# Top-k rounds of a routed group spread over two images, and expert weight scales taken earlier, in a fused attention and mixture-of-experts kernel

## The chip, the cores and the metric

One core of one Trainium2 chip. The metric is device time of one execution in microseconds (us), median over runs. A second number, the span, goes from the first to the last instruction of the execution that was profiled.

## What is computed

32 images. Each gives 196 patch tokens, to which 128 text tokens are joined: S = 324 tokens of width 256. A retention attention with gate follows, then a layer with 8 experts in which every expert takes its own 81 best tokens of each image (top-k over the tokens), and adds its weighted result back.

```python
h = tok(x, W_embed, b_embed, pos_embed)            # patches, 196 tokens an image
h = jnp.concatenate([h, txt], axis=1)              # 324 tokens
h = h + attn(layernorm(h), Wq, Wk, Wv, W1, W2, gn_w, gn_b)
x2 = layernorm(h)
probs = softmax(einsum('ntd,ed->nte', x2, gate_w))
g, m = top_k(probs.transpose(0, 2, 1), 81)         # per image and expert
xin = x2[batch, m]                                 # 8 experts x 81 tokens
y = gelu(einsum('nekd,edf->nekf', xin, w1)) @ w2   # f = 1024
h = h.at[batch, m].add(g[..., None] * y)
```

## The kernel before

The program is one list of steps, which `plan()` writes and every engine walks through in the same order; each engine takes from a step what is its own, and semaphores join them. An engine never passes a step that it waits in.

**Attention.** `attention_steps()` writes the front of the list. An image has the pieces ("attn", i, 0) to ("attn", i, 12), and pieces of image i+1 stand between those of image i: 0 is the embedding, 1 the turning of the first normalised rows (`xh`) and the making of `xT` and `kT` (`xT` lies in the memory of `x2T`, and bears its name in the trace), 2 the query projection and `qT`, 3 the gate (`s2`), 4 the state, 5 to 7 the scores and the retention, 8 the rows and their group norm (`rn`), 9 the turning of `rn` and `oT`, 10 the mixing product, 11 the turning of the second normalised rows (`xs`), 12 the router's scores. "norm1", "post" and "norm2" are VectorE's steps between them. A gap, a number of points, stands with each piece; an image has 42.

**Groups.** The images are routed in nine groups of 2, 4, 4, 4, 4, 4, 4, 4 and 2 images. When the last image of group g has been routed ("soft"), its top-k is found during the first image of group g+1: "turnp" turns the probabilities on TensorE, ("choose", g, -1) copies them to `val`, then come 11 rounds ("choose", g, r) on VectorE: `max`, `max_index` and `match_replace` on 32 rows of 331, eight tokens a round. "topk" packs the result (`pack`), and "index" turns `pack` on TensorE into a corner of a PSUM bank (`pa`, columns 64 on of bank 3), copies it to `idx` on VectorE, and has GpSimd fetch the rows of the first two experts. Before, three rounds stand behind piece 7, one each behind 8, 9, pieces 1 and 2 of the next image, "post" and "norm2", and the last two behind piece 4 of the next image; "index" stands behind piece 11, still in the first image.

**Experts.** `expert_steps()` makes a part for each group: 8 experts, each with "gather" (turning the fetched rows), eight "mm1" (w1, f = 0 to 7), "mm2" (w2) in four pieces, and "back" (turning the result, which GpSimd then adds to the output). `opens()` names the front step at which the next part begins: before, piece 7 of the second image of the next group. `plan()` lays the experts of a part evenly, by cost over gap points, between that step and the step that opens the next part.

**Weights.** The first group's experts (part 0) have 2 images, so 162 columns; all others of the list but the last part have 324. While part 0 runs, the float32 weights of each expert n are loaded, measured and split in two float16 halves: ("reduce", n, k) takes the largest value of half k on VectorE (line 1244), GpSimd joins the partitions, "scales" works out the scales on VectorE (lines 1255 to 1265), "hi" writes the high part on ScalarE (line 955), "lo" the low part on VectorE (line 1271); SyncE stores them and loads the next half behind "lo". Later groups load the stored halves. `prepare_steps()` hangs these steps behind expert steps:

```python
for key, step in ((("mm2", n - 2, 0, 0), ("reduce", n, 0)), (("mm2", n - 2, 1, 1), ("reduce", n, 1)),
                  (("mm1", n - 1, 3), ("scales", n)), (("mm1", n - 1, 3), ("hi", n, 0)),
```

Of the kernel before, what the change touches and what calls it, by code (L numbers as in the profile page):

```python
# [92 lines left out]
C_IDX = 64  # L93
# [19 lines left out]
def fetched(e):  # L113

    return 16 * sum(SIZES[group_of(k)] for k in range(e % 2, e + 1, 2))
# [11 lines left out]

def attention_steps():
# [3 lines left out]
    front = [(0, ("attn", 0, 0)), (0, ("norm1", 0))]  # L132
    front += [(GAP[p], ("attn", 0, p)) for p in (1, 2, 3, 4)]
    for i in range(B):
        g, s = GROUP[i]
        more = i + 1 < B
        chosen = g - 1 if s == 0 and g else None
        rounds = iter(range(ROUNDS))

        def choose(n):  # L140
            return [(0, ("choose", chosen, r)) for _, r in zip(range(n), rounds)] if chosen is not None else []

        front += [(GAP[p], ("attn", i, p)) for p in (5, 6, 7)]
        if chosen is not None:
            front += [(0, ("turnp", chosen)), (0, ("choose", chosen, -1))]
        front += choose(3) + [(GAP[8], ("attn", i, 8))] + choose(1)
        if more:
            front += [(0, ("attn", i + 1, 0))]
        front += [(GAP[9], ("attn", i, 9))] + choose(1)
        if more:  # L150
            front += [(0, ("norm1", i + 1))]
        front += [(GAP[10], ("attn", i, 10))]
        if more:
            front += [(GAP[1], ("attn", i + 1, 1))] + choose(1)
            front += [(GAP[2], ("attn", i + 1, 2))] + choose(1)
        front += [(0, ("post", i))] + choose(1)
        if more:
            front += [(GAP[3], ("attn", i + 1, 3))]
        front += [(0, ("norm2", i))] + choose(1)
        if more:  # L160
            front += [(GAP[4], ("attn", i + 1, 4))]
        front += choose(ROUNDS)
        if chosen is not None:
            front += [(0, ("topk", chosen))]
        front += [(GAP[11], ("attn", i, 11))]
        if chosen is not None:
            front += [(0, ("index", chosen))]
        front += [(GAP[12], ("attn", i, 12))]
        if i + 1 == FIRST[g + 1]:
            front += [(0, ("soft", g))]  # L170
    g = NG - 1
    front += [(GAP_ROUTE, ("turnp", g)), (0, ("choose", g, -1))]
# [1285 lines left out]
```

## Time and profile before

| what | value |
|---|---|
| runs, median of 3 | 2065.89 us (2062.64 to 2072.06) |
| profiled execution, its own time | 2061.93 us |
| its span | 2060.1 us |
| TensorE (PE) busy | 1714.7 us, 83% |
| VectorE (DVE) busy | 1292.3 us, 63% |
| ScalarE (ACT) busy | 808.1 us, 39% |
| GpSimd (POOL) busy | 759.1 us, 37% |
| granted TensorE clock, mean | 0.918 |

Busy shares are means over the whole span. The page's slices show PE at nine tenths from about the tenth slice to the end, with the granted clock at full speed, but for one slice in four or five, in which the clock and PE both fall. The work of one image, from one embedding to the next, is a good unit: the stretches below are cut there.

### The profile page before, as it was taken

The numbers are of one execution on the slowest core, as the hardware profiler recorded it, in microseconds if no ns is written. First come the engines' busy times: TensorE is split into PE (matmuls) and PEld (weight loads), VectorE is DVE, ScalarE is ACT, GpSimd is POOL, SyncE is SP. The second block draws the span as 40 slices with busy tenths as digits, with TensorE's granted clock in tenths as the row PEclk, the third lists the DMA queues.
The fourth block names the chain that finished last, engine by engine and source line by source line (L and its number), as shares of the span: only waits on it lengthen the run. The fifth ranks groups of instructions, "written<-read, shape, count | busy, mean of one in ns | idle before, by whom it ended". The sixth has DMA issues, their size and how long they took to land. (4 is left out here: it accounts for less than half of the span.)

```text
span 2060.1 us, 37991 instructions
## 1 busy us (share of the span) xinstructions
PE 1714.7 (83%) x15037; PEld 1335.9 (65%) x15037; DVE 1292.3 (63%) x3275; ACT 808.1 (39%) x1502; POOL 759.1 (37%) x598
## 2 busy tenths in 40 slices
PE   3665776759997999979997999889997999789887
PEld 2554665657775777757775777667775777566576
DVE  3667686866668565766566666756676666844422
ACT  1121434334443344434442444424443444335455
POOL 0001232135432544244432543244424543265354
PEclk8766888769998999989998999989998999899999
DMA  9765498657876778757776888757776787355575
GB/s 132 158 136 102 58 236 172 150 124 167 162 154 123 152 135 160 150 136 159 158 156 109 170 161 159 147 105 156 160 153 143 150 161 155 80 147 159 150 212 158
DMA packets 215466, 304.60 MB, mean 148 GB/s; under 512 B 60642, under 2 KB 189882, under 8 KB 196858
## 3 DMA queue, kind: packets, MB, share of 16 engines
q1 hardware_dynamic: 139186, 123.86, 37.7%
q10 hardware_dynamic: 20552, 135.65, 19.4%
q0 software_dynamic: 55552, 42.68, 13.2%
q8 instruction: 119, 1.95, 0.4%
q14 instruction: 57, 0.47, 0.1%
HBM read 242.52 MB, written 59.41 MB: 147 GB/s over the span
## 5 line engine op out<-in xcount | busy, mean ns | idle before, releaser
L764 PE MATMUL pf<-xin,wr 128*128 128x324 f16 (+1 forms) x3456 | 486.1, 289 | 72.5 <-ACT h1f L902 60.0
L1383 POOL DMA_INDIRECT out_dram<-y,slout x200 | 360.5, 1803 | 432.8 <-ACT y L930 372.4
L786 PE MATMUL pf<-h,wr 128*128 128x324 f16 (+1 forms) x3456 | 486.2, 296 | 0.0
L764 PEld LDWEIGHTS pf<-xin,wr 128*128 128x128 f16 x3456 | 311.9, 98 | 204.3 <-ACT h1f L902 81.6
L1236 DVE SCALAR_TENSOR_TENSOR h<-h1f,wsc,h 128x648 f16<-128x648 f32 (+1 forms) x288 | 243.3, 846 | 312.4 <-ACT h L910 309.8
L786 PEld LDWEIGHTS pf<-h,wr 128*128 128x128 f16 x3456 | 327.2, 102 | 115.1 <-issue 0.6
L1368 POOL DMA_INDIRECT xg<-x_split,idx x256 | 263.6, 1030 | 302.2 <-PE pf L744 146.2
L902 ACT ACTIVATE h1f<-pf,wsc 128x324 f32<-128x324 f32 (+1 forms) x576 | 276.3, 496 | 169.9 <-PE pf L764 163.7
L919 ACT COPY yT<-pf 128x324 f32<-128x324 f32 (+1 forms) x144 | 57.2, 399 | 593.0 <-PE pf L786 593.0
L565 PE MATMUL pa<-we,xt 128*98 128x256 f32 x768 | 176.3, 387 | 0.0
L910 ACT ACTIVATE h<-h1f,wsc 128x648 f16<-128x648 f32 (+1 forms) x216 | 167.5, 775 | 7.0
L565 PEld LDWEIGHTS pa<-we,xt 128*98 128x98 f32 x768 | 166.4, 245 | 2.5
L1055 DVE TENSOR_TENSOR sc<-pa,cst 98x784 f32<-98x784 f32 (+1 forms) x96 | 98.4, 1053 | 69.8 <-PE pa L628 69.8
L1352 POOL TENSOR_TENSOR kt<-xh,cst 98x512 f32<-98x512 f32 x32 | 33.8, 1057 | 266.3 <-DVE xh L995 251.9
L666 PE MATMUL pa<-w2g,oT 128*98 128x256 f32 (+1 forms) x384 | 94.1, 397 | 27.5 <-DVE oT L1118 27.5
L666 PEld LDWEIGHTS pa<-w2g,oT 128*98 128x98 f32 (+1 forms) x384 | 67.4, 181 | 49.1 <-DVE oT L1118 33.0
L608 PE MATMUL pa<-x2T,aw 128*128 128x324 f16 x384 | 65.5, 326 | 36.0 <-DVE qT L1077 36.0
L1338 POOL TENSOR_SCALAR s<-s,undo,gn 128x324 f32<-128x324 f32 x64 | 41.8, 661 | 131.8 <-DVE s L1080 122.4
L930 ACT ACTIVATE y<-pf,gs 128x256 f32<-128x256 f32 (+1 forms) x200 | 78.7, 458 | 0.7 <-PE pf L797 0.7
L608 PEld LDWEIGHTS pa<-x2T,aw 128*128 128x128 f16 x384 | 37.4, 104 | 63.1 <-DVE qT L1077 46.4
L1343 POOL TENSOR_TENSOR xhl<-xs,xhl 128x768 f16<-128x768 f32 x32 | 55.4, 1732 | 59.6 <-ACT xhl L893 52.5
L1070 DVE SCALAR_TENSOR_TENSOR x2T<-pa,x2T 128x648 f16<-128x648 f32 x32 | 26.6, 832 | 79.1 <-ACT x2T L868 79.1
(146 smaller groups left out, 2229.8 us busy)
## 6 DMA issues: line engine op xcount, KB each, us to landing
wr<-w_split ACTq DMA_DIRECT2D x128, 1024.0 KB, 6.7
xt<-in_x_dram SPq DMA_DIRECT2D x160, 196.0 KB, 6.6
xt<-in_x_dram SPq DMA_DIRECT2D x96, 189.0 KB, 12.0
w_split<-wr SPq DMA_DIRECT2D x16, 1024.0 KB, 6.2
raw<-in_L_ffn_w_dram SPq DMA_DIRECT2D x22, 512.0 KB, 9.7
xe<-in_x_dram SPq DMA_DIRECT2D x32, 196.0 KB, 9.4
out_dram<-h SPq DMA_DIRECT2D x32, 196.0 KB
x_split<-xhl SPq DMA_DIRECT2D x32, 196.0 KB
```

What stands on the lines that cost most here:

```text
L565: last = pe.matmul(pa[0:HP, 0, D * c:D * (c + 1)], patches(xt, j, c), we[:, j, :], start=j == 0, stop=j == ES - 1)
L608: last = pe.matmul(pa[:, m, 0:S], aw[:, wp, AW + m, hf, :], xT[:, xp, hf, :], start=hf == 0 and k == 0, stop=hf == DH - 1 and k == 2)
L666: last = pe.matmul(pa[0:n, bank, o:o + D], oT[:, hf, t0:t0 + n], w2g[:, hf, :], start=hf == 0, stop=hf == DH - 1)
L764: last = pe.matmul(pf[:, m % 2, 0:n], wr[:, e % 2, 0, wp, o:o + P], xin[:, e % 2, hf, xp, 0:n], start=k == 0, stop=k == 5)
L786: last = pe.matmul(pf[:, 2 + dh, 0:n], wr[:, e % 2, 1, wp, o:o + P], hidden(e)[:, hp, f, :], start=k == 0, stop=k == 3 * FO - 1)
L902: act.activation(h1f[:, m // 2 % 2, m % 2, 0:n], pf[:, m % 2, 0:n], ACT.Gelu, scale=wsc[:, e % NE, 0:1])\
L910: act.activation(hidden(e)[:, 0, f - 1:f + 1, :], h1f[:, m // 2 % 2, :, 0:n], ACT.Copy, scale=wsc[:, e % NE, 1:2]).then_inc(c_hh, 1)
L930: act.activation(y[0:n, e % 2, c, :], pf[0:n, bank, o:o + D], ACT.Copy, scale=gs[0:n, group_of(e) % 2, e % NE, c:c + 1]).then_inc(c_y, 1)
L1055: return dve.tensor_tensor(dst, src, m, ALU.mult)
L1236: dve.scalar_tensor_tensor(hidden(e)[:, 1, f - 1:f + 1, :], pair, scale, hi, ALU.mult, ALU.subtract)\
L1368: pool.indirect_dma_start(out=xg[0:CAP, e % 2, s, :], out_offset=None, in_=scr_x[g % 2][0:SIZES[g] * S], in_offset=bass.IndirectOffsetOnAx ...
L1383: pool.indirect_dma_start(out=out_rows, out_offset=bass.IndirectOffsetOnAxis(ap=slout[0:n, g % 2, e % NE, c:c + 1], axis=0), in_=y[0:n, e ...
```

## The change

Three things are altered in the list of steps, and two buffers follow.

1. **Rounds.** For the groups 1 to 6 (`calm`), eight of the 11 rounds stay in the first image of the next group (three behind piece 7, one behind 8, two behind 10, one behind piece 2 of the next image, one behind "post"), and the last three with "topk" go behind piece 7 of the second image. "index" goes behind the embedding that follows, ahead of piece 9 of that second image, and waits on TensorE for `rn` and on VectorE for the turning of `rn`. The groups 0 and 7 keep all rounds in one image, two of them elsewhere by a step. The index goes to columns that nothing else uses at that time (`C_IDX`).
2. **Parts.** The part of such a group opens at piece 12 of the second image in place of piece 7: 30 of an image's 42 points later. A third buffer of split rows (`scr_x`) lets the rows of the next group be stored meanwhile.
3. **Scales.** For the experts 2 to 7 of part 0, "reduce" of the first half stands behind `mm1` 7 of expert n-2 (it was behind its first `mm2`), "reduce" of the second half behind that first `mm2` (it was behind the last), and "scales" behind the last `mm2` of expert n-2 (it was two `mm1` further on, right ahead of "hi"). "hi" and "lo" stay.

```diff
-C_IDX = 64
+C_IDX = 3 * P
+QUICK = {"mask": 3, 8: 1, 10: 2, 2: 1, "post": 1, "norm2": 1, 4: ROUNDS}
+CALM = ({"mask": 3, 8: 1, 10: 2, 2: 1, "post": 1}, {"mask": ROUNDS})
+def calm(g):
+    return 0 < g and g + 1 < NG and SIZES[g + 1] > 2
+def rounds_behind(i, where, left):
+    if i < FIRST[1]:
+        return None, 0
+    g, s = GROUP[i][0] - 1, GROUP[i][1]
+    if calm(g):
+        n = CALM[s].get(where, 0) if s < 2 else 0
+    else:
+        n = QUICK.get(where, 0) if s == 0 else 0
+    return g, min(n, left.get(g, ROUNDS))
...
+        choose(i, "mask")
+        put(GAP[8], ("attn", i, 8), i, 8)
         if more:
-            front += [(0, ("attn", i + 1, 0))]
+            put(0, ("attn", i + 1, 0))
+        if s == 1 and calm(g - 1):
+            put(0, ("index", g - 1))
+        put(GAP[9], ("attn", i, 9))
...
-        for key, step in ((("mm2", n - 2, 0, 0), ("reduce", n, 0)), (("mm2", n - 2, 1, 1), ("reduce", n, 1)),
-                          (("mm1", n - 1, 3), ("scales", n)), (("mm1", n - 1, 3), ("hi", n, 0)),
+        for key, step in ((("mm1", n - 2, 7), ("reduce", n, 0)), (("mm2", n - 2, 0, 0), ("reduce", n, 1)),
+                          (("mm2", n - 2, 1, 1), ("scales", n)), (("mm1", n - 1, 3), ("hi", n, 0)),
...
-    return step[0] == "rest" or (step[0] == "attn" and step[2] == 7 and GROUP[step[1]][1] == 1 and GROUP[step[1]][0] > 0)
+    if step[0] != "attn" or GROUP[step[1]][0] == 0 or GROUP[step[1]][1] != 1:
+        return step[0] == "rest"
+    return step[2] == (12 if calm(GROUP[step[1]][0] - 1) else 7)
...
                 def turn_index(g):
                     pe.wait_ge(c_pick, g + 1)
-                    if g + 1 < NG:
+                    if calm(g):
+                        pe.wait_ge(c_rn, 2 * FIRST[g + 1] + 4)
+                    elif g + 1 < NG:
                         pe.wait_ge(c_x2T, FIRST[g + 1] + 1)
...
                 def index(g):
                     dve.wait_ge(m_iT, g + 1)
-                    if g + 1 < NG:
+                    if calm(g):
+                        dve.wait_ge(M_RT, FIRST[g + 1] + 2)
+                    elif g + 1 < NG:
                         dve.wait_ge(M_RTR, FIRST[g + 1] + 1)
```

TensorE around the index of group 2, before (`xs`: piece 11; `pack`: the index; lines of the kernel before):

```order
L764 MATMUL pf<-xin,wr 128x324 x12
L786 MATMUL pf<-h,wr 128x324 x12
L618 MATMUL pa<-xh,kt 128x128 x4
L574 MATMUL pa<-cst,xs 128x128 x6
L730 MATMUL pa<-cst,pack 81x32
L786 MATMUL pf<-h,wr 128x324 x12
L674 MATMUL pa<-gateT,x2T 128x8 x6
```

and now, in the second image (lines of the changed kernel: 811 is `mm1`, 833 `mm2`, 701 the rows of piece 8, 610 the embedding, 777 the index, 844 "back", 619 the turning of `rn`):

```order
L833 MATMUL pf<-h,wr 128x324 x12
L811 MATMUL pf<-xin,wr 128x324 x6
L701 MATMUL pa<-wv,rT 98x128 x4
L701 MATMUL pa<-wv,rT 128x128 x2
L610 MATMUL pa<-we,xt 98x256 x12
L777 MATMUL pa<-cst,pack 81x32
L811 MATMUL pf<-xin,wr 128x324 x6
L844 MATMUL pf<-cst,yT 128x128 x4
L844 MATMUL pf<-cst,yT 68x128 x2
L811 MATMUL pf<-xin,wr 128x324 x18
L619 MATMUL pa<-cst,sq 128x98 x2
```

The index has left the place right behind the turning of `xs`, and stands behind the embedding of the following image.

VectorE in the first image of a group, from `xh` ("norm1") to the second making of `xT` and `kT`, before:

```order
L995 TENSOR_SCALAR xh<-h,mv,rs 128x256 x3
L1070 SCALAR_TENSOR_TENSOR x2T<-pa,x2T 128x648
L1072 TENSOR_TENSOR kT<-pa,cst 128x648
L1184 MAX top<-val 32x8
L1186 MAX_INDEX topi<-top,val 32x8
L1187 MATCH_REPLACE val<-top,val 32x331
```

and now (1281 and 1285 are an expert's split, 1272 the copies of gathered rows, 1117 and 1119 `xT` and `kT`):

```order
L1281 TENSOR_SCALAR h<-h1f,wsc 128x648
L1285 SCALAR_TENSOR_TENSOR h<-h1f,wsc,h 128x648 x2
L1231 MAX top<-val 32x8
L1233 MAX_INDEX topi<-top,val 32x8
L1234 MATCH_REPLACE val<-top,val 32x331
L1231 MAX top<-val 32x8
L1233 MAX_INDEX topi<-top,val 32x8
L1234 MATCH_REPLACE val<-top,val 32x331
L1272 COPY xin<-pf 128x648 x2
L1117 SCALAR_TENSOR_TENSOR x2T<-pa,x2T 128x648
L1119 TENSOR_TENSOR kT<-pa,cst 128x648
```

Two rounds, three instructions of an expert's split and two copies now stand between `xh` and `xT`, where nothing stood.

VectorE at the scales of an expert of part 0, before (1255 to 1265 are the scales, 1118 is `oT`):

```order
L1244 TENSOR_REDUCE am<-raw 128x1
L1236 SCALAR_TENSOR_TENSOR h<-h1f,wsc,h 128x324
L1255 TENSOR_SCALAR amc<-amr 128x2
L1257 TENSOR_SCALAR pw<-amc 128x2
L1260 RECIPROCAL pinv<-pw 128x2
```

and now (1304 to 1314 are the scales, 1036 and 1042 the end of "norm1"; the second half's "reduce" stands 14 rows ahead of 1304):

```order
L1036 SCALAR_TENSOR_TENSOR rs<-rt,rs 128x3
L1042 TENSOR_SCALAR xh<-h,mv,rs 128x256 x3
L1117 SCALAR_TENSOR_TENSOR x2T<-pa,x2T 128x648
L1119 TENSOR_TENSOR kT<-pa,cst 128x648
L1304 TENSOR_SCALAR amc<-amr 128x2
L1306 TENSOR_SCALAR pw<-amc 128x2
```

Between the reduction and the scales that need GpSimd's answer, one instruction stood; now `oT`, "norm1", `xT` and `kT` stand there.

## Rows read from the trace of the kernel before

**Rows 1.** Windows from embedding to embedding: plain, top-k, the next; last another top-k.

```profile
core 0: us, PE busy (x) PEld busy (x) DVE busy (x) ACT busy (x) POOL busy (x), PEclk, DMA share, GB/s
571.60:624.00 52.40, 49.52 (x445) 38.13 (x445) 35.48 (x93) 24.80 (x46) 18.63 (x14) 1.00 0.77 148
624.00:692.00 68.00, 55.66 (x448) 41.99 (x447) 46.67 (x127) 21.38 (x41) 23.53 (x19) 0.85 0.64 129
692.00:746.00 54.00, 50.02 (x445) 38.14 (x444) 33.84 (x80) 24.03 (x45) 25.62 (x22) 1.00 0.77 156
...
1532.00:1597.00 65.00, 52.22 (x447) 39.75 (x446) 46.03 (x125) 21.37 (x41) 22.62 (x18) 0.89 0.65 131
```

**Rows 2.** Timeline of PE in the first image of group 3: start, duration, idle before.

```profile
649.12 1.82 PE L608 MATMUL pa<-x2T,aw 128*128 128x324 f16 x12 [1.13 <-DVE qT L1077]
...
656.63 1.58 PE L618 MATMUL pa<-xh,kt 98*128 98x128 f32 x8 [2.38 <-DVE s L1080]
659.74 1.54 PE L574 MATMUL pa<-cst,xs 128*128 128x128 f32 x6 [1.53 <-DVE xs L995]
667.91 0.34 PE L730 MATMUL pa<-cst,pack 32*81 32x32 f32 x1 [6.63 <-DVE pack L1197]
```

**Rows 3.** Windows within that image, cut at PE's waits.

```profile
654.20:657.10 2.90, 0.52 (x5) 0.50 (x5) 2.79 (x7) 0.00 (x0) 0.51 (x1) 1.00 0.82 205
657.10:661.30 4.20, 2.65 (x12) 1.95 (x11) 3.92 (x16) 0.83 (x1) 1.37 (x3) 0.51 0.03 8
...
667.90:677.60 9.70, 9.69 (x40) 6.66 (x41) 0.29 (x2) 0.29 (x1) 2.44 (x3) 0.50 0.30 47
```

**Rows 4.** Waits of PE from 467 to 1756 us: total, times, longest.

```profile
PE pa L730 <- DVE pack L1197: 33.2, 5, 6.6
```

**Rows 5.** Groups by shape: the three instructions of a round, on 32 rows.

```profile
L1184 DVE MAX8 top<-val 32x8 f32<-32x331 f32 x77 | 37.4, 486 | 1.0
L1186 DVE FIND_INDEX8 topi<-top,val 32x8 uint32<-32x331 f32 x77 | 37.3, 484 | 0.0
L1187 DVE MATCH_REPLACE8 val<-top,val 32x331 f32<-32x331 f32 x77 | 36.7, 476 | 0.0
```

**Rows 6.** Timeline of a plain image: VectorE from the copies to `xT`, and PE's projection.

```profile
806.35 0.87 DVE L1223 COPY xin<-pf 128x648 f16<-128x648 f16 x2
...
811.52 1.06 DVE L995 TENSOR_SCALAR xh<-h,mv,rs 128x256 f32<-128x256 f32 x3
815.94 0.83 DVE L1070 SCALAR_TENSOR_TENSOR x2T<-pa,x2T 128x648 f16<-128x648 f32 x1 [3.36 <-ACT x2T L868]
...
818.97 0.98 PE L599 MATMUL pa<-x2T,aw 128*128 128x324 f16 x6
```

**Rows 7.** GpSimd's indirect transfers, groups of the page.

```profile
L1383 POOL DMA_INDIRECT out_dram<-y,slout x200 | 360.5, 1803 | 432.8 <-ACT y L930 372.4
...
L1368 POOL DMA_INDIRECT xg<-x_split,idx x256 | 263.6, 1030 | 302.2 <-PE pf L744 146.2
```

**Rows 8.** Part 0: its window, then waits of PE and ACT, and one "hi".

```profile
207.00:457.00 250.00, 171.28 (x1593) 149.66 (x1593) 184.25 (x444) 91.70 (x162) 69.53 (x49) 0.79 0.68 147
...
PE pf L764 <- ACT h1f L902: 26.4, 5, 8.7
...
ACT wr L955 <- DVE wsc L1265: 23.6, 6, 5.7
...
313.49 2.00 ACT L955 ACTIVATE wr<-h,wscale 128x2048 f16<-128x2048 f32 x1 [4.96 <-DVE wsc L1265]
```

**Rows 9.** DMA issues of the page: a weight half's loads, KB each, us to landing.

```profile
raw<-in_L_ffn_w_dram SPq DMA_DIRECT2D x22, 512.0 KB, 9.7
```

**Rows 10.** An expert's products, by shape, and the window of an image without experts.

```profile
L786 PE MATMUL pf<-h,wr 128*128 128x324 f16 x2688 | 419.3, 310 | 0.0
L764 PE MATMUL pf<-xin,wr 128*128 128x324 f16 x2688 | 411.6, 301 | 25.7 <-ACT h1f L902 25.3 <-DVE xin L1223 0.4
...
66.00:112.00 46.00, 29.48 (x207) 23.74 (x208) 29.25 (x74) 9.95 (x13) 4.28 (x5) 0.69 0.69 140
```

More of the change, by code:

```diff
@@ L125, in images_before, with put, choose @@
     return (n - half + 1) // 2
-def attention_steps():
-    front = [(0, ("attn", 0, 0)), (0, ("norm1", 0))]
-    front += [(GAP[p], ("attn", 0, p)) for p in (1, 2, 3, 4)]
+QUICK = {"mask": 3, 8: 1, 10: 2, 2: 1, "post": 1, "norm2": 1, 4: ROUNDS}
[11 more added lines that the diff above has]
+    return g, min(n, left.get(g, ROUNDS))
+def attention_steps():
+    left, front = {}, []
+    def put(gap, step, i=None, where=None):
+        front.append((gap, step))
+        if where is not None:
+            choose(i, where)
+    def choose(i, where):
+        g, n = rounds_behind(i, where, left)
+        for _ in range(n):
+            left[g] = left.get(g, ROUNDS) - 1
+            front.append((0, ("choose", g, ROUNDS - 1 - left[g])))
+            if not left[g]:
+                front.append((0, ("topk", g)))
+    put(0, ("attn", 0, 0))
+    put(0, ("norm1", 0))
+    for p in (1, 2, 3, 4):
+        put(GAP[p], ("attn", 0, p))
     for i in range(B):
@@ L136, in attention_steps @@
         more = i + 1 < B
[L137 to L146, printed above, removed]
+        for p in (5, 6, 7):
+            put(GAP[p], ("attn", i, p))
@@ L159, in attention_steps @@
-        front += [(0, ("norm2", i))] + choose(1)
+            put(GAP[3], ("attn", i + 1, 3))
+        put(0, ("norm2", i), i, "norm2")
         if more:
[L161 to L168, printed above, removed]
+            put(GAP[4], ("attn", i + 1, 4), i, 4)
+        elif g:
+            choose(i, 4)
@@ L169, in attention_steps @@
+        put(GAP[11], ("attn", i, 11))
+        if g and s == 0 and not calm(g - 1):
+            put(0, ("index", g - 1))
+        put(GAP[12], ("attn", i, 12))
         if i + 1 == FIRST[g + 1]:
-            front += [(0, ("soft", g))]
+            put(0, ("soft", g))
     g = NG - 1
-    front += [(GAP_ROUTE, ("turnp", g)), (0, ("choose", g, -1))]
-    front += [(GAP_ROUND, ("choose", g, r)) for r in range(ROUNDS)] + [(0, ("topk", g)), (0, ("index", g))]
-    return front + [(GAP_REST, ("rest",))]
+    put(GAP_ROUTE, ("turnp", g))
@@ L177, in expert_steps @@
+    put(0, ("choose", g, -1))
+    for r in range(ROUNDS):
+        put(GAP_ROUND, ("choose", g, r))
+    put(0, ("topk", g))
+    put(0, ("index", g))
+    put(GAP_REST, ("rest",))
+    return front
 def expert_steps():
```

25 lines of the change are left out of this document (13 added, 12 removed).

## The prediction

> **What bounds the kernel now.** I read the page first, then windows cut at the embeddings, then the timeline and the waits of TensorE (PE) inside them. In a plain image PE is busy 49.5 of 52.4 us at the full clock, while VectorE (DVE) has 35.5 us of work [rows 1]: PE bounds it. The next image, in which all 11 rounds of a group's top-k run, takes 68.0 us, the last such one 65.0 (there are five, for the groups 2 to 6), and the image behind it takes 54.0 [rows 1]. The excess of the two over a plain image (mean of 52.4 and 54.0, 53.2) is on the mean 66.5 - 53.2 = 13.3 us, by two roads. First, PE stands idle: 1.13 us for `qT`, 2.38 for `s2`, 1.53 for `xs`, 6.63 for `pack` [rows 2]; its idle time is 68.0 - 55.7 = 12.3 us where a plain image has 2.9 [rows 1]. Second, PE's busy time is 55.7 us in place of 49.5 for like instructions, with a mean granted clock of 0.85 [rows 1]. The fall to the lower level (0.50, 1.2 GHz) comes ahead of the longest wait: the clock is 1.00 up to 657.1 and 0.51 from there to 661.3, where the wait for `pack` starts, and 0.50 still from 667.9 to 677.6, with PE busy 9.7 of 9.7 us [rows 3]. The five waits for `pack` sum to 33.2 us, 6.6 each [rows 4].
>
> Part 0, from 207 to 457 us, is bound otherwise: PE is busy 171 of 250 us at a clock of 0.79, DVE 184 [rows 8]; chains between engines set its pace.
>
> **The wait for `pack`.** A round is 0.486 + 0.484 + 0.476 = 1.45 us [rows 5], 11 are 16 us; DVE has 52.4 - 35.5 = 17 us idle in each of two images [rows 1]. The index now stands behind the embedding of the second image. Its `pack` needs the three rounds behind piece 7, which run beside the retention, two expert pieces and the rows on PE. So the 6.63 us go, for the groups 1 to 6.
>
> **What is late next, in the first image.** Rounds stay ahead of `s2`: one behind `qT`, one behind "post". But between the projection and the gate PE now has two `mm2` where it had two `mm1`: 24 products for 12, and 12 of these take 1.8 us, as the gate's do [rows 2]; and a split of DVE's leaves the place. So 1.8 us more of cover and one split less against a wait of 2.38 [rows 2]: I take 0.1, bounds 0 and 2.4. `xs` has one `mm1` less ahead of it on PE, 0.9 us, but `s2` is no longer late: 1.1 in place of 1.53.
>
> New is a wait for `xT` and `kT`. In a plain image DVE idles 3.36 us ahead of `xT`; both are ready at 815.94 + 0.83 + as much again, 817.6, and PE projects at 818.97 [rows 6]: a slack of 3.4 + 1.4 = 4.8 us. PE's own work from the mixing to the projection changes little (two `mm1`, a back and an `mm2` go, two gathers and two `mm2` come, some 1.6 less; the mixing starts 0.8 later, behind three `mm1` in place of one `mm2`): slack 4.0. Into it go two rounds, 2.9, a split of three instructions, some 2.3, and two copies, 0.87 [rows 6]; in all 6.1. PE waits about 2.1 us. Bounds: 0, if split and copies find other idle time; 6.1, if there is no slack.
>
> **The clock there.** Waits of 2.38 and 1.53 us, 1.6 us apart, are followed by the half clock, while the lone 1.13 before them is not [rows 2, 3]. One wait of 2.1 lies between these cases. I take a fall in half the groups, and a short one, since no 6.6 us follow: about 3 us each, 1.5 on the mean. Bounds: 0, and half of the 20.5 us from 657.1 to 677.6 [rows 3], 10. The Trainium skill, in "TensorE: Matmul & The Clock Gate" (Part 1, "HAM oscillation"), puts such a fall down to long idle stretches such as a wait for a transfer. Its next section ("A second HAM failure mode") tells of small idle times, often enough, between groups of matmuls that do the same. The fall in rows 3 stands ahead of the long wait, which agrees with the second. By the first the 1.5 us would be none; by the second both images of a group could fall.
>
> The first image then has, over a plain one, 2.1 for `xT`, 0.1 for `s2`, some 0.8 for `xs` and the index's and the probabilities' turning, and 1.5 for the clock: 4.5, in place of 13.3.
>
> **What is late next, in the second image.** Its three rounds hide as above. On PE the index waits for `rn`, which is made while the embedding runs: 0. On DVE the index waits for the turning of `rn`, and two splits queue behind it that used to run in that time. So `oT` comes two splits, about 1.8 us, later, and PE has three `mm1` (2.7 us) ahead of the mixing: 1 us, bounds 0 and 1.8. On GpSimd eight fetches of 1.03 and three additions of 1.80 us [rows 7], 13.6 in all, now stand ahead of the decayed keys (`kt`) that the state waits for, most of an image later: 0, at most 2. With the top-k's tail gone from its start I leave this image at 54.
>
> **Plain images.** The experts shift by 1.4 against the pieces, so the small waits fall elsewhere; two `mm2` now cover `qT` and its 1.13 [rows 2]. I take -0.6 each, bounds -1.5 and +1.5.
>
> A group of four: -8.8 for the first image, 0, and three times -0.6 (the first image's plain part too): **-10.6; five groups -53**. Bounds: only the wait goes, -6.6 each; the whole excess goes, -14 each.
>
> **Group 1** is routed within part 0, with the same wait and other cover: -8 (0 to -12). **Group 7** keeps its rounds in one image, under denser experts: -3 (0 to -8).
>
> **Parts 30 of 42 points later.** The eight experts of part 0 now lie over 198 points, not 168, those of part 6 over 138. So 30/168 x 8 = 1.43 big experts move from an image behind part 0 to the last images. A big expert's products are (419.3 + 411.6) / 56 = 14.8 us [rows 10], with its turnings some 16.8; 1.43 of them are 24 us, and part 6 has hardly idle PE time to take them. In return 0.71 image, 0.71 x 52.5 = 37.5 us of today, has no big experts. That costs between its share of DVE's work, some 15 us, if part 0's idle time takes the rest, and 0.71 x 46.0 = 33, by an image without experts [rows 10]. Sum: 24 - 37.5 + 15 to 33, so +1.5 to +19.5; I take the middle, **+10**.
>
> **Scales.** ScalarE waited 23.6 us, six times, for the scales of the experts 2 to 7, and PE 26.4 us, five times, for the gelu queued behind "hi" [rows 8]. "hi" itself is 2.0 us [rows 8] and stays there. With the scales long ready I let PE's waits fall to that and a little more, 3 us each: **-12**, bounds 0 and -20. What it may cost: the second "reduce" moves towards its own load, which lands 9.7 us after issue [rows 9], and is issued behind the "lo" of the expert before. One whole "lo", a "reduce", splits and pieces of attention stand between on DVE, so I take nothing; at worst DVE holds an image's chain for part of the 9.7 us, five times, which would use up the 12.
>
> **Sum.** -53 - 8 - 3 + 10 - 12 = -66 us on an execution of 2061.9: 1996. The median of the runs, 2065.9, is 0.2% above that execution; on its scale I give **2000 us**. A measurement of this kernel can tell about 0.5%, 10 us, from no change.
>
> **The rivals.**
> - *Full cover* (0.20): the clock falls in no routed image past part 0, and `xT` is in time. 5 x -14 - 10 - 5 + 5 - 16 = -96: 1970. For it: no wait near 6 us is left, and PE's idle time is in short pieces. Against: the fall in rows 3. By the Trainium skill's rule on long stretches, above, it goes this way as far as the clock goes.
> - *The late parts eat the gain* (0.14): -8 for a group, the full 19.5 for the parts, nothing for the scales, since chains through DVE set part 0's pace: -40 - 4 + 19.5 = -25: 2041.
> - *The wait only moves* (0.08): PE waits its 6.1 us for `xT`, and the clock falls as long as before. Nothing is won in the groups; scales and parts cancel: -4 to -6, 2061.
> - *The clock falls twice a group* (0.05), the slower side: the wait for `xT` brings the half clock in the first image, those for `oT` and `kt` in the second, each as long as now. First image as before; second + 2 idle + 7 clock: 5 x 9 + 10 - 12 = +43: 2109. It decides where two waits of some 2 us stand close together in the second image too, as in rows 2; I count one of 1. The Trainium skill's second mode, above, would make it this one.
>
> **How the numbers follow.** My forecast has 0.53. Faster by over 0.5%: 0.53 + 0.20 + 0.14 = 0.87; within it 0.08; slower 0.05. The range, 1962 to 2046, goes from near the sum of all best ends (-70 - 12 - 8 + 1.5 - 20 = -108, 1958) to just past the case of the late parts.
>
> **What would show it.** PE's waits for `pack` gone between 470 and 1750 us, and six for `kT` of about 2 us; embeddings some 57, 54, 52.5 and 52.5 us apart; the routed image's clock above 0.93. In part 0, ScalarE's wait for the scales near zero and PE's for the gelu halved, with its end 10 to 30 us later. Wrong would be: a second fall of the clock in a group, DVE waiting for raw weights, or plain images over 54 us.

## The result and the profile after

The changed kernel takes **2004.94 us** (median of 4 runs, 2001.73 to 2005.79), the kernel before 2064.26 in the runs beside it (median of 4): a ratio of 0.9703, 95% interval 0.9675 to 0.9731. The forecast was 2000, the range 1962 to 2046. The profiled execution took 2005.79 us, its span is 2004.0. I cut both spans at the same embeddings (the starts of the embedding, line 565 before and 610 after, from the timeline, counted from 0):

| stretch | before | after | difference |
|---|---|---|---|
| start to embedding 11 (part 0, group 1) | 624 | 609 | -15 |
| embedding 11 to 28 (five routed images, 12 plain ones) | 972 | 918 | -54 |
| embedding 28 to the end | 464 | 477 | +13 |

Within the middle stretch, by the image's place behind the start of its group:

| image | before, mean | after, each | difference of the mean |
|---|---|---|---|
| first (routed), five | 66.9 | 56.9, 56.9, 54.0, 54.0, 55.7 | -11.4 |
| second, four | 54.1 | 53.0, 53.4, 53.3, 53.5 | -0.8 |
| third, four | 52.5 | 50.7, 51.5, 51.5, 51.5 | -1.2 |
| fourth, four | 52.9 | 57.9, 57.0, 53.7, 53.7 | +2.7 |

In the windows of the changed kernel from embedding to embedding (columns as in [rows 1]), these are in turn a fourth image, the routed one behind it, the second and the third:

```profile
551.00:609.00 58.00, 52.08 (x451) 40.20 (x450) 39.39 (x94) 25.70 (x46) 23.47 (x18) 0.94 0.68 146
609.00:666.00 57.00, 52.17 (x447) 39.60 (x447) 47.16 (x126) 22.93 (x43) 15.06 (x10) 0.94 0.66 133
666.00:719.00 53.00, 49.58 (x447) 38.50 (x447) 32.40 (x79) 22.67 (x43) 29.62 (x24) 1.00 0.82 165
719.00:770.00 51.00, 49.39 (x447) 38.61 (x447) 32.17 (x80) 23.12 (x44) 25.48 (x21) 1.00 0.81 173
```

The routed image lost 11 of the 68.0 us in [rows 1], and its clock rose from 0.85 to 0.94. But the fourth image, once plain, is now the longest: PE is busy 52.1 us there where 49.4 do in the third, and its clock too is 0.94.

TensorE's waits from 467 to 1700 us (total, times, longest), those above 10 us:

```profile
PE pf L811 <- ACT h1f L949: 37.6, 33, 4.3
PE pa L619 <- DVE xs L1042: 22.6, 21, 1.7
PE pa L644 <- DVE kT L1119: 16.2, 6, 3.1
```

The 33.2 us for `pack` [rows 4] have no row any more. New are the waits for `kT`, one of 3.1 us in each of the five routed images (and one of 0.8). The waits for `qT`, 25.8 us in 23 before (467 to 1756 us), are down to one of 0.5. And a wait for a gelu (`h1f`) reaches 4.3 us; before, those waits summed to 18.6 us, none above 1.0. The wait for `kT` in the timeline of a routed image, VectorE (DVE) from `xh` on, then PE's projection:

```profile
623.04 1.06 DVE L1042 TENSOR_SCALAR xh<-h,mv,rs 128x256 f32<-128x256 f32 x3
624.02 0.55 DVE L1281 TENSOR_SCALAR h<-h1f,wsc 128x648 f16<-128x648 f32 x1
624.60 2.37 DVE L1285 SCALAR_TENSOR_TENSOR h<-h1f,wsc,h 128x648 f16<-128x648 f32 x2
626.89 0.49 DVE L1231 MAX8 top<-val 32x8 f32<-32x331 f32 x1
...
629.95 0.88 DVE L1272 COPY xin<-pf 128x648 f16<-128x648 f16 x2
630.76 0.81 DVE L1117 SCALAR_TENSOR_TENSOR x2T<-pa,x2T 128x648 f16<-128x648 f32 x1
...
632.46 1.78 PE L644 MATMUL pa<-x2T,aw 128*128 128x324 f16 x6 [3.07 <-DVE kT L1119]
```

An expert's split (L1281, L1285), two rounds and copies fill VectorE without a gap from 624.02 to 630.76, 6.7 us, the 6.1 of the forecast and a little more.

The clock at the end of such waits and behind them, in windows: for the wait of 3.07 above (629.39 to 632.46); behind one of 3.08 in the routed image that starts at 1046; and for a 4.3-us wait for a gelu in a fourth image (587.88 to 592.19).

```profile
631.50:638.40 6.90, 5.94 (x23) 3.36 (x24) 4.87 (x13) 0.43 (x1) 0.00 (x0) 0.51 0.66 184
...
1065.00:1078.00 13.00, 9.92 (x75) 7.08 (x74) 11.55 (x35) 2.87 (x6) 0.35 (x1) 1.00 0.94 215
...
590.60:594.00 3.40, 1.81 (x10) 0.82 (x10) 1.98 (x5) 1.94 (x3) 0.00 (x0) 0.50 0.94 311
```

The lower level (0.50, 1.2 GHz) comes late in the wait for `kT` in one group, and the like wait of another group passes without it. Between the embeddings 11 and 28 the granted clock stands at it for 85 us before, all of them in the routed images; after, for 17 us in three of the five routed images, and for 10 in two fourth ones.

Part 0, its waits of PE, ScalarE (ACT) and VectorE in the changed kernel from 207 to 467 us:

```profile
PE pa L653 <- DVE qT L1124: 10.5, 3, 6.8
...
PE pf L811 <- ACT h1f L949: 6.3, 4, 3.1
...
PE pa L663 <- DVE s L1127: 5.9, 4, 3.3
...
DVE am L1293 <- DMA h<-in_L_ffn_w_dram: 5.3, 1, 5.3
...
ACT wr L1002 <- DVE wsc L1314: 1.3, 1, 1.3
```

ScalarE's wait for the scales fell from 23.6 us to 1.3, PE's for the gelu behind it from 26.4 to 6.3 [rows 8]. Yet the first stretch is only 15 us shorter.

**Why the fourth image got longer.** The changed kernel's timeline around the router's softmax of such an image ("soft": `lmax`, `ldif`, then `lexp` on ScalarE), with PE, GpSimd (POOL) and ScalarE beside it:

```profile
586.01 1.28 ACT L994 ACT_TABLE_LOAD   x1
586.01 2.16 POOL L1432 DMA_INDIRECT out_dram<-y,slout  x1 [0.30 <-issue]
...
587.00 2.97 DVE L1204 TENSOR_TENSOR ldif<-lg,lmax 128x96 f32<-128x96 f32 x1
587.51 2.33 POOL L1392 TENSOR_TENSOR xhl<-xs,xhl 128x768 f16<-128x768 f32 x1
...
590.01 0.28 ACT L994 ACTIVATE lexp<-ldif 128x96 f32<-128x96 f32 x1 [2.71 <-DVE ldif L1204]
...
590.31 1.28 ACT L949 ACT_TABLE_LOAD   x1
...
591.60 0.95 ACT L949 ACTIVATE h1f<-pf,wsc 128x324 f32<-128x324 f32 x2
...
592.19 1.26 PE L811 MATMUL pf<-xin,wr 128*128 128x324 f16 x4 [4.31 <-ACT h1f L949]
```

`ldif`, a small subtraction on VectorE, takes 2.97 us. It ends at 589.97, 0.13 behind GpSimd's subtraction `xhl` (587.51 + 2.33). The record of that subtraction overlaps the push ahead of it, which ends at 586.01 + 2.16 = 588.17; from there on it takes 1.67 us, about its usual 1.65. `lexp` waits for it, the gelu stands behind `lexp` and two loads of ScalarE's table, PE waits 4.31 us for the gelu, and the clock falls. GpSimd's subtraction comes then because three pushes of an expert's additions (L1432) stand right ahead of it. Both instructions over the whole kernel (nanoseconds: least, median, longest), before and then after:

```profile
L1343 POOL TENSOR_TENSOR xhl<-xs,xhl x32: 1631/1649/2465, 93.4 to 1850.2; 128x768 f16<-128x768 f32 x32
...
L1157 DVE TENSOR_TENSOR ldif<-lg,lmax x9: 209/257/259, 145.9 to 1859.0; 128x96 f32<-128x96 f32 x7, 128x48 f32<-128x48 f32 x2
```

```profile
L1392 POOL TENSOR_TENSOR xhl<-xs,xhl x32: 1629/2326/2357, 95.7 to 1795.4; 128x768 f16<-128x768 f32 x32
...
L1204 DVE TENSOR_TENSOR ldif<-lg,lmax x9: 208/257/2968, 147.7 to 1803.0; 128x96 f32<-128x96 f32 x7, 128x48 f32<-128x48 f32 x2
```

`ldif` takes some 2.96 us in the groups 2 to 4 (fourth images of 57 to 58 us) and 0.26 to 0.29 in the groups 5 and 6 (53.7 us), where it was over before the subtraction began.

### The profile page after: what moved, and what is told of

It reads as the page before. It is cut to its first block and busy times, and to the rows that moved or that the text cites. A ratio compares the mean times of both kernels' runs of the same rounds, so it can differ in the third digit from the quotient of the medians.

```text
span 2004.0 us, 37994 instructions
## 1 busy us (share of the span) xinstructions
PE 1703.2 (85%) x15037; PEld 1334.3 (67%) x15037; DVE 1320.9 (66%) x3275; ACT 811.8 (41%) x1502; POOL 768.8 (38%) x598
## 5 line engine op out<-in xcount | busy, mean ns | idle before, releaser
L1432 POOL DMA_INDIRECT out_dram<-y,slout x200 | 354.7, 1773 | 466.2 <-ACT y L977 365.0
L833 PE MATMUL pf<-h,wr 128*128 128x324 f16 (+1 forms) x3456 | 469.6, 293 | 0.0
L811 PEld LDWEIGHTS pf<-xin,wr 128*128 128x128 f16 x3456 | 316.0, 99 | 202.1 <-ACT h1f L949 68.1
L833 PEld LDWEIGHTS pf<-h,wr 128*128 128x128 f16 x3456 | 320.9, 100 | 115.3 <-issue 3.3
L1285 DVE SCALAR_TENSOR_TENSOR h<-h1f,wsc,h 128x648 f16<-128x648 f32 (+1 forms) x288 | 246.2, 865 | 224.4 <-ACT h L957 220.6
L1417 POOL DMA_INDIRECT xg<-x_split,idx x256 | 279.0, 1090 | 274.9 <-DVE idx L1257 143.3
L928 ACT COPY rT<-pa 128x648 f32<-128x648 f32 x32 | 22.4, 699 | 232.2 <-PE pa L688 232.2
L1401 POOL TENSOR_TENSOR kt<-xh,cst 98x512 f32<-98x512 f32 x32 | 42.2, 1320 | 132.3 <-DVE xh L1042 124.8
L1150 DVE TENSOR_REDUCE ss<-sq 128x16 f32<-128x512 f32 x64 | 32.2, 543 | 89.1 <-ACT sq L933 89.1
L653 PE MATMUL pa<-x2T,aw 128*128 128x324 f16 x384 | 67.5, 332 | 15.1 <-DVE qT L1124 15.1
L1392 POOL TENSOR_TENSOR xhl<-xs,xhl 128x768 f16<-128x768 f32 x32 | 67.1, 2096 | 32.8 <-ACT xhl L940 25.6
## 6 DMA issues: line engine op xcount, KB each, us to landing
xt<-in_x_dram SPq DMA_DIRECT2D x96, 189.0 KB, 11.4
```

The source lines that it names most:

```text
L653: last = pe.matmul(pa[:, m, 0:S], aw[:, wp, AW + m, hf, :], xT[:, xp, hf, :], start=hf == 0 and k == 0, stop=hf == DH - 1 and k == 2)
L811: last = pe.matmul(pf[:, m % 2, 0:n], wr[:, e % 2, 0, wp, o:o + P], xin[:, e % 2, hf, xp, 0:n], start=k == 0, stop=k == 5)
L833: last = pe.matmul(pf[:, 2 + dh, 0:n], wr[:, e % 2, 1, wp, o:o + P], hidden(e)[:, hp, f, :], start=k == 0, stop=k == 3 * FO - 1)
L1285: dve.scalar_tensor_tensor(hidden(e)[:, 1, f - 1:f + 1, :], pair, scale, hi, ALU.mult, ALU.subtract)\
L1417: pool.indirect_dma_start(out=xg[0:CAP, e % 2, s, :], out_offset=None, in_=scr_x[g % 3][0:SIZES[g] * S], in_offset=bass.IndirectOffsetOnAx ...
L1432: pool.indirect_dma_start(out=out_rows, out_offset=bass.IndirectOffsetOnAxis(ap=slout[0:n, g % 2, e % NE, c:c + 1], axis=0), in_=y[0:n, e ...
```

## The experiments

Each ran beside the kernel before on the same chip, and its ratio is to that kernel. Where a run is an edit of the kernel before, its gain is taken from the ratio; where it is one of the changed kernel, from the two medians. The kernel before had medians of 2060.4 to 2065.3 us beside the different runs, so such a difference can be some 5 us off; where the two ratios give another size, it is named.

**The scales alone**, in the kernel before:

```diff
-        for key, step in ((("mm2", n - 2, 0, 0), ("reduce", n, 0)), (("mm2", n - 2, 1, 1), ("reduce", n, 1)),
-                          (("mm1", n - 1, 3), ("scales", n)), (("mm1", n - 1, 3), ("hi", n, 0)),
+        for key, step in ((("mm1", n - 2, 7), ("reduce", n, 0)), (("mm2", n - 2, 0, 0), ("reduce", n, 1)),
+                          (("mm2", n - 2, 1, 1), ("scales", n)), (("mm1", n - 1, 3), ("hi", n, 0)),
```

> The kernel before, with only the three moves of the weight scales in part 0. By the theory of the prediction: 12 us less than before (0 to 20), ScalarE's wait for the scales in part 0 near zero in place of 23.6 us, PE's wait for the gelu there halved from 26.4, and everything behind part 0 as before, each routed image still with its wait of 6.6 us for pack. By the rival, that chains through VectorE set part 0's pace: ScalarE's wait goes as well, but the time stays within 4 us of before, and PE's waits for the gelu come back as waits for VectorE.

Measured: 2057.72 us, 0.9974 (0.9962 to 0.9985), **-5.4**. Its waits from 207 to 457 us:

```profile
PE pa L618 <- DVE s L1080: 10.6, 4, 5.5
...
PE pf L764 <- ACT h1f L902: 8.5, 5, 2.9
DVE am L1244 <- DMA raw<-in_L_ffn_w_dram: 7.4, 2, 5.6
...
PE pa L608 <- DVE qT L1077: 5.0, 1, 5.0
```

PE's wait for the gelu fell by 18 us. But VectorE now waits 7.4 us for raw weights (and 2.1 once for another half), with `qT` and `s` queued behind it, which PE wants. In the kernel before, PE's waits for these two were:

```profile
PE pa L618 <- DVE s L1080: 7.6, 4, 3.9
...
PE pa L608 <- DVE qT L1077: 4.0, 2, 2.7
```

The same with the second half's reduction one `mm2` later (the part of the line that differs):

```diff
-... (("mm2", n - 2, 0, 0), ("reduce", n, 1)),
+... (("mm2", n - 2, 1, 0), ("reduce", n, 1)),
```

> The kernel before with the scales moved as in the change, but for the second half's reduce, which stands one mm2 later. With the moved scales alone VectorE waited 7.4 us, twice, for raw weights, and PE's waits for s2 and qT in part 0 grew by as much. If that wait is what ate the scales' gain (12 us forecast, 5 measured), it goes, and the time is 9 to 12 us less than before. If part 0 is held by VectorE's chains anyway, it stays at 3 to 7 us less than before.

Measured: 2053.21, 0.9959 (0.9946 to 0.9973), **-8.4**. VectorE's waits for loads went from 9.5 us to 4.9, PE's for `s` to 6.7 and for `qT` to 3.4. The two intervals overlap, so the 3 us between them are not shown. And 8.4 lies between the two expectations: the loads' wait is at most a part of what the scales' gain lacked. The other way round, the changed kernel with the three scale steps where they stood before:

```diff
-        for key, step in ((("mm1", n - 2, 7), ("reduce", n, 0)), (("mm2", n - 2, 0, 0), ("reduce", n, 1)),
-                          (("mm2", n - 2, 1, 1), ("scales", n)), (("mm1", n - 1, 3), ("hi", n, 0)),
+        for key, step in ((("mm2", n - 2, 0, 0), ("reduce", n, 0)), (("mm2", n - 2, 1, 1), ("reduce", n, 1)),
+                          (("mm1", n - 1, 3), ("scales", n)), (("mm1", n - 1, 3), ("hi", n, 0)),
```

> The changed kernel with the three weight-scale steps back in their old places. If the scales are worth what they are worth on the kernel before (5 us), this takes 5 us more than the changed kernel, with ScalarE's wait for the scales back at some 20 us. If the stretched part 0 has room for them anyway, the time is the same within 3 us; if they matter more there, since the stretched part leaves TensorE barer, 10 us more.

Measured: 2012.10, 0.9762 (0.9747 to 0.9776), so the scales are worth **-7** in the changed kernel (-12 by the two ratios). PE's wait for the gelu is back at 15.1 us in part 0, ScalarE's for the scales at 17.2.

**The late parts alone**, in the kernel before, with the third buffer:

```diff
-    return step[0] == "rest" or (step[0] == "attn" and step[2] == 7 and GROUP[step[1]][1] == 1 and GROUP[step[1]][0] > 0)
+    if step[0] != "attn" or GROUP[step[1]][0] == 0 or GROUP[step[1]][1] != 1:
+        return step[0] == "rest"
+    return step[2] == (12 if calm(GROUP[step[1]][0] - 1) else 7)
```

> The kernel before, with only the late opening of the parts (and the third buffer that it needs); rounds, index and scales stand as before. By the prediction's term 10 us more than before (1.5 to 19.5): part 0 and the image behind it 5 to 22 us less to embedding 9, the last images from embedding 28 on some 13 to 24 us more, and the routed images in the middle with their waits for pack as before. By the rival, that the late parts fall where PE idles anyway, no more than before, and the wait for pack is shorter or longer by the other work ahead of it.

Measured: 2070.02, 1.0027 (1.0013 to 1.0042), **+5.6**. PE's waits for `pack` stay, and those for a gelu more than double (18.6 us, none above 1.0, in the kernel before), from 467 to 1756 us:

```profile
PE pf L771 <- ACT h1f L909: 42.4, 29, 10.0
PE pa L737 <- DVE pack L1204: 30.1, 5, 6.0
```

The profiled execution is the longest of the twelve, 9 us above their median. In it the stretch to embedding 11 is 10 us longer than before, not shorter as expected, the end behind embedding 28 is 22 longer, as expected, and the middle 15 shorter: PE waits 0.5 us for `qT` there, not 25.8. And `ldif` is held up here already:

```profile
L1164 DVE TENSOR_TENSOR ldif<-lg,lmax x9: 208/258/2956, 146.0 to 1870.7; 128x96 f32<-128x96 f32 x7, 128x48 f32<-128x48 f32 x2
```

Its fourth images of the groups 2 to 4 take 57.0 to 58.2 us, against 52.9 before. So it is the shift of the experts by 30 points, not the spreading of the rounds, that brings the additions right ahead of the subtraction.

**All rounds in the first image**, the index where the change has it:

```diff
-CALM = ({"mask": 3, 8: 1, 10: 2, 2: 1, "post": 1}, {"mask": ROUNDS})
+CALM = (QUICK, {})
```

> The changed kernel, but for the groups 1 to 6 all 11 rounds stand in the first image again, where the groups 0 and 7 have them; the index stays in the second image, and the parts open late. If the gain comes from the index's place alone, the time is that of the changed kernel within 5 us: no wait for pack is left, and the last rounds only fill idle time of VectorE. If spreading the rounds matters, the last four rounds, about 6 us of VectorE, hold up the first image's tail: waits of 2 to 4 us for lg and the score mask, the half clock in all five routed images, and 15 to 25 us over the changed kernel.

Measured: 2019.78, 0.9788 (0.9769 to 0.9807), +15 over the changed kernel (+18 by the ratios). There is no wait for `pack` from 467 to 1700 us either. Beside those for `kT`, unchanged, PE waits for the router's logits:

```profile
PE pa L644 <- DVE kT L1119: 16.2, 6, 3.1
PE pa L673 <- DVE lg L1170: 9.7, 5, 2.4
```

The half clock, expected in all five routed images, came in two of them. So the place of the index alone removes the wait for `pack`. Spreading the rounds is worth the other 15 us. With the scales' -7 and the parts' +5.6, the 59.3 us between the medians leave about -43 for the index's place (-37 by the ratios), by difference: it was not run alone, and the sum takes it that the four add up.

**Two rounds behind piece 4** in place of the two ahead of `xT`:

```diff
-CALM = ({"mask": 3, 8: 1, 10: 2, 2: 1, "post": 1}, {"mask": ROUNDS})
+CALM = ({"mask": 3, 8: 1, 2: 1, "post": 1, 4: 2}, {"mask": ROUNDS})
```

> The changed kernel, with the two rounds that stand behind piece 10 of a first image moved behind piece 4 of the next one, past xs. If these two rounds make PE's wait for kT (16.2 us, six times) and the falls of the clock behind it, the wait goes to below 0.5 us each, four of the later falls with it, and the time is 12 to 22 us less. If VectorE has no idle time behind piece 4 either, the wait comes back at lg or the score masks, 2 to 3 us each, and the time stays within 5 us of the changed kernel.

Measured: 1999.84, 0.9681 (0.9655 to 0.9707), -5; this interval overlaps that of the changed kernel, so the total alone shows no gain. The profiled execution took 1992.42. PE's waits:

```profile
PE pa L673 <- DVE lg L1170: 5.5, 5, 1.2
...
PE pa L644 <- DVE kT L1119: 0.8, 1, 0.8
```

The `kT` waits are gone and all five routed images take 52.2 us, as the theory had it. But two fourth images still take 57.0 and 57.9, with `ldif` at 2.95, and a third image takes 54.3, so the total fell short of the expectation.

**The softmax later**, behind piece 5 of the next image:

```diff
+            if p == 5 and g and s == 0:
+                put(0, ("soft", g - 1))
...
-        if i + 1 == FIRST[g + 1]:
+        if i + 1 == B:
```

> The changed kernel, with the softmax of a group moved from behind piece 12 of its last image to behind piece 5 of the next image, so that it runs beside an expert's mm2 and not between its mm1. In the changed kernel PE waits 4.31 us for the gelu behind the softmax in the groups 2 to 4, where VectorE's ldif takes 2.95 us and not 0.26. If the place among the mm1 makes this wait (ScalarE stands at the exponential, with its table loads, while PE needs the gelu), it goes in all groups, and the time is 12 to 25 us less. If only the meeting of ldif with GpSimd's subtraction makes it, and that meets something else now, less than 5 us.

Measured: 1995.53, 0.9661 (0.9642 to 0.9681), -9.4. `ldif` is 0.26 us in every group, the fourth images of the groups 2 to 4 take 52.8 to 53.3 us in place of 57.0 to 57.9, and PE's wait for the gelu ahead of `mm1` is 19.9 us from 467 to 1700, none above 1.0. The gain falls short of the expectation, by some 4 us that the move costs at group 7: its image takes 62.9 in place of 58.6, with a wait of 4.1 us for a gelu ahead of a gather. Since the place and the meeting with the subtraction both changed here, this run does not tell the two causes apart; the run with GpSimd's additions later does.

**Both of these**, the softmax later for the groups 1 to 6 alone:

```diff
-CALM = ({"mask": 3, 8: 1, 10: 2, 2: 1, "post": 1}, {"mask": ROUNDS})
+CALM = ({"mask": 3, 8: 1, 2: 1, "post": 1, 4: 2}, {"mask": ROUNDS})
...
+            if p == 5 and g and s == 0 and calm(g - 1):
+                put(0, ("soft", g - 1))
...
-        if i + 1 == FIRST[g + 1]:
+        if i + 1 == FIRST[g + 1] and not calm(g):
```

> The changed kernel with the two rounds of piece 10 moved behind piece 4, and the softmax of the groups 1 to 6 moved behind piece 5 of the next image (that of the group 7 stays, since with it moved the last images took 4 us more). If the wait for kT and the gelu wait behind the softmax are two costs that stand side by side, their gains add: 5 and 9 and 4 us, some 18 less than the changed kernel, so 1985 to 1988, with all routed images at 52 to 53 us and no half clock between the groups 2 and 6. If removing one only uncovers the other's cost (both shift VectorE's work against TensorE's), the time is that of the better of the two, 1995.

Measured: 1980.35, 0.9603 (0.9585 to 0.9620), -24.6 (-21 by the ratios): the two (-5 and -9.4) add up, with the 4 us of group 7 that are left out here and up to 6 more. With the second half's reduction later as well:

```diff
-... (("mm2", n - 2, 0, 0), ("reduce", n, 1)),
+... (("mm2", n - 2, 1, 0), ("reduce", n, 1)),
```

> The kernel with rounds behind piece 4 and the softmax behind piece 5, and the second half's reduce one mm2 later as well. If the raw weights' wait that was taken away on the kernel before (3 us) costs the same in the stretched part 0, 2 to 4 us less than without: 1976 to 1978. If part 0 has room for it, the same within 2 us.

Measured: 1984.99, 0.9619 (0.9598 to 0.9641): no gain, its interval overlaps the last one's. And with group 7 made calm too:

```diff
-    return 0 < g and g + 1 < NG and SIZES[g + 1] > 2
+    return 0 < g and g + 1 < NG
```

> The same, and group 7 is treated like the groups 1 to 6: rounds over images 30 and 31, index in image 31, its part from piece 12 of image 31 on. If the wait for pack that group 7 kept (7.4 us in the changed kernel, with 10 to 14 us at half clock) is worth what it was in the other groups, 8 to 13 us less, 1964 to 1970. If the index now waits on PE for rn in the last image, where no embedding stands ahead of it, and the last parts lose the cover that they had, nothing or up to 10 us more.

Measured: 1985.37, 0.9629 (0.9608 to 0.9651): nothing. PE's index waits there, from 1720 us on, are still 11.2 us:

```profile
PE pa L779 <- DVE sq L1158: 6.3, 1, 6.3
PE pa L779 <- DVE pack L1246: 4.9, 1, 4.9
```

The wait only has another name: the index now waits in the last image for VectorE's norm of the rows (`sq`), where no further image lies that could cover it.

**GpSimd's additions later**, in the changed kernel: an expert's additions are pushed at the last `mm1` of the next expert. At "back", the step before, GpSimd takes them up at once, waits for ScalarE's `y`, and holds what is queued behind, the subtraction too.

```diff
-                    elif step[0] == "back":
+                    elif step[0] == "mm1" and step[2] == FO - 1 and step[1]:
+                        add_back(step[1] - 1)
+                    elif step[0] == "back" and step[1] == NX - 1:
                         add_back(step[1])
```

> The changed kernel, with GpSimd's additions of an expert's result issued four mm1 later (behind the next expert's mm1 7), so that its subtraction at piece 11 is not pushed back into the softmax. If the meeting of ldif with that subtraction makes the long wait, ldif is at 0.26 us in all groups, PE's waits of 4.31 us for the gelu fall to 1.0 to 1.6, and the time is 7 to 12 us less than the changed kernel. If the exponential's table loads between the mm1 are what counts, the waits stay near 4 us and the time within 3 us.

Measured: 1978.02, 0.9595 (0.9574 to 0.9617), **-27** (-22 by the ratios), above the 7 to 12 expected. `ldif` never takes over 0.26 us, and GpSimd's subtraction is back at 1.65 us, with no push right ahead of it:

```profile
L1392 POOL TENSOR_TENSOR xhl<-xs,xhl x32: 1627/1647/2371, 93.9 to 1770.8; 128x768 f16<-128x768 f32 x32
...
L1204 DVE TENSOR_TENSOR ldif<-lg,lmax x9: 208/258/259, 146.5 to 1778.3; 128x96 f32<-128x96 f32 x7, 128x48 f32<-128x48 f32 x2
```

GpSimd's own waiting ahead of the additions fell from 466 us to 209, by the groups of the page (433 before [rows 7]):

```profile
L1432 POOL DMA_INDIRECT out_dram<-y,slout x200 | 355.0, 1775 | 208.7 <-ACT y L977 122.0
```

All five fourth images of the groups 2 to 6 take 52.7 or 52.8 us (57.9, 57.9, 57.0, 53.7 and 53.7 in the changed kernel, 17 us more together). The rest of the 27 is spread: the third images go from some 51.5 to 50.7, and the longest second step of a split on VectorE from 3.58 to 2.05 us. Behind part 0, from 467 to 1700 us, the changed kernel has 21 subtractions of GpSimd right behind a push, and in 15 of them a VectorE instruction is stretched (three times `ldif`, else mostly a split) until just behind the subtraction's end; with the additions later, in none. That these others make the rest of the gain is argued from the rows, not run apart.

**Additions later and two rounds behind piece 4**, the softmax where the change has it.

```diff
-CALM = ({"mask": 3, 8: 1, 10: 2, 2: 1, "post": 1}, {"mask": ROUNDS})
+CALM = ({"mask": 3, 8: 1, 2: 1, "post": 1, 4: 2}, {"mask": ROUNDS})
...
-                    elif step[0] == "back":
+                    elif step[0] == "mm1" and step[2] == FO - 1 and step[1]:
+                        add_back(step[1] - 1)
+                    elif step[0] == "back" and step[1] == NX - 1:
```

The expectation calls the additions "early" and "earlier"; that is a slip: they stand later in the list than in the changed kernel, behind the subtraction.

> The changed kernel with both single edits: two rounds behind piece 4 in place of the two behind the normalised rows, and GpSimd's additions at an expert's last mm1 in place of its back step; the softmax step stays where the change has it. Theory (two separate losses): the wait for kT (16.2 us, six, with some half clock behind) and the late additions that hold up ldif are independent. With the additions early, ldif is 0.26 us in every group although the softmax step has not moved, and the routed images fall from 54 to 55 us to some 52.2, as they did in the run with the rounds alone: five or six times -2.5, so about 1965 us (1960 to 1970). Rival 1 (only one limit at a time): PE is already at its own pace in the run with the additions alone, and the rounds give what they gave on the medians before, -5: 1973. Rival 2 (the additions move into the rounds' way): GpSimd's earlier additions meet VectorE's rounds, which get longer than 0.49 us each, and the routed images stay at 54 to 55: 1978 or more.

Measured: **1968.97**, 0.9527 (0.9510 to 0.9544), the best of all, clear of both kernels. It lies between the theory's 1965 (range to 1970) and the first rival's 1973. The routed images tell them apart: 51.7 to 52.0 us each, against 54 to 55.2 with the additions alone, and `ldif` is 0.26 us everywhere. The second and third rows are a routed image and the fourth one of its group, the first the stretch from 484 to 1640 us, embeddings 9 to 30 and some us on both sides:

```profile
484.00:1640.00 1156.00, 1097.18 (x9921) 854.83 (x9920) 819.73 (x2062) 522.96 (x953) 518.39 (x407) 1.00 0.79 162
...
602.00:653.00 51.00, 48.48 (x441) 37.65 (x441) 45.71 (x125) 22.04 (x42) 14.61 (x10) 1.00 0.73 148
...
757.00:810.00 53.00, 49.78 (x452) 38.78 (x451) 37.70 (x94) 25.81 (x47) 23.06 (x18) 1.00 0.78 159
```

The routed image, 68.0 us in [rows 1], is now as short as a plain one, and the clock is 1.00 throughout that stretch.

## Why the prediction was right, point by point

The total came 5 us above the forecast, and its largest part, the wait for `pack`, went by the mechanism it named. Not all terms held: that the sum came so near is partly luck, since errors of both signs offset each other.

- **The wait for `pack` goes** (groups 1 to 6). Right, and the run with all rounds in one image shows that the index's place does it. In group 1, forecast at -8, the wait of 8.2 us for `pack` became one of 3.5 for the norm of the rows (`sq`): the index does wait there for `rn`, which I took at 0. What group 1 gave in time was not measured apart.
- **The wait for `kT`.** Forecast 2.1 us, measured 3.1 in each of five. Right in kind, 1 us short: VectorE's chain is 6.7 us, not 6.1, and the slack a little smaller. The run with the rounds behind piece 4 shows that the two rounds cause it.
- **`s2`, the second image, `kt`.** PE waits for `s2` once, 0.6 us, for `qT` once, 0.5, and neither for `oT` nor for `kt` between 467 and 1700. The second image takes 53.3 us, forecast 54.
- **The clock.** Forecast a short fall in half the groups, 1.5 us on the mean. There are falls in three of five, 17 us at half speed together; an estimate of their cost is half of that, 1.7 each on the mean. I had read rows 3 loosely: the fall at 657.1 stands behind the wait of 2.38 alone, and the one of 1.53 began only at 658.2. Of the two rules of the Trainium skill weighed there ("TensorE: Matmul & The Clock Gate", Part 1, "HAM oscillation" and "A second HAM failure mode"), neither says it whole: the fall comes with one wait of 3.1 us for another engine, not a wait for a transfer and not many small ones, and the same wait of 3.1 goes by without one in two groups.
- **The routed image**: forecast 8.8 + 0.6 less, measured 11.4 less. **Plain images**: forecast -0.6 each. The fourth image gained +2.7 instead: this is the step that failed. I put the experts' shift at "the small waits fall elsewhere" and bounded it by +1.5, having looked at PE's waits alone. GpSimd's queue, where three additions now stand right ahead of the subtraction, I looked at for `kt` only. The two errors, the routed images' and the fourth ones', cancel by luck: 17 images gave -54, the forecast has -52 for the same ones.
- **The signs of being wrong**: all three that I named did appear. A second fall of the clock and plain images over 54 us came in the fourth images, by a road that was on no list of rivals; and VectorE waited 5.3 us for raw weights in part 0, where it waited for none before. The total alone would not have told.
- **Late parts**: forecast +10, measured +5.6 by itself, interval 2.7 to 8.7 (0.0013 and 0.0042 of 2063). Right in sign and within the bounds, but not in its parts: by the rows of that run (an execution above its median) the end is 22 us longer, near the 24 forecast, but the start, forecast 4.5 to 22.5 us shorter, is 10 longer, and 15 us come back in the middle, where I had put the shift's effect under plain images. In the changed kernel the end is +13 from embedding 28 on, PE busy 163.6 us in place of 149.3 up to embedding 31.
- **Scales**: forecast -12, measured -5.4 and -7 (-12 by the ratios of the second). The waits named fell as far as expected, and further, but only some 5 of the 18 us that PE no longer waits for the gelu came out of the time. By the rows, other waits behind VectorE's chain grew (the reason given for the second rival), and the reductions now wait for their loads, where I took nothing: 7.4 us in two waits with the scales alone, 5.3 in one in the changed kernel, with PE's wait for `qT` at 10.5 where it was 4.0. The worst case, part of 9.7 us five times, did not come.
- **Group 7**: forecast -3, measured nothing: its wait and the last group's together are 11.0 us before and 11.7 after, the first growing from 6.6 to 7.4. I moved it past denser experts without asking what came late there.

By the table, the start gave -15 (forecast -8 - 12, and the return of the late parts, -4.5 to -22.5: it fell short), the middle -54, the end +13.

## What to carry to other kernels

When a step waits behind a fixed point of a list, first ask whether its consumer can stand later: here that was worth, by difference, two to three times as much as spreading the work ahead of it. And when pieces of a list move against each other, go through every engine's queue, the ones with much idle time too: GpSimd was busy 38% of the span, and pushing its additions four `mm1` later was worth 22 to 27 us, 17 of them in the fourth images by way of VectorE, ScalarE, PE and the clock.

## What was not expected of the hardware

- A subtraction of 128x96 on VectorE took 2.95 to 2.97 us in place of 0.26, and ended 0.12 to 0.13 us behind a subtraction of GpSimd. The Trainium skill, "SBUF — State Buffer" (Who interferes with whom), says that a VectorE instruction with two inputs in SBUF contends with a GpSimd instruction that reads SBUF, and that whichever issues second is blocked until the other is done. The full blocking agrees. The order doesn't, by the recorded starts: 587.00 for `ldif`, 587.51 for the subtraction, and `ldif` was last. GpSimd's recorded spans overlap one another (a push of 2.16 us from 586.01, the subtraction from 587.51), so a recorded start need not be the true one, and the order stays open.
- GpSimd's side hardly pays: the subtraction's median of 2.33 us in place of 1.65 is no slowing. All 21 long records lie behind a push and overlap its end by 0.64 to 0.68 us; from that end they take 1.67 to 1.69, and in six of them no VectorE instruction is stretched. Where `ldif` is not hit, mostly a split on VectorE is (its second step 3.58 us at the longest, median 0.89). From 467 to 1700 us, PE waits over 4 us only where it was `ldif`. In the kernel before, without a push right ahead, six subtractions of 1.96 us each meet a split of 2.20: there both are longer.
- A wait of 3.07 to 3.08 us of PE comes with a fall of the clock, late in the wait or just behind it, in three groups and not in two, with the same instructions on both sides. I have no row that tells them apart.
